# A two-layer block on eight cores: every core writes only 512 rows, and the first half of layer 2 makes keys, values and state alone

**Profile.** One profiled execution on the slowest core, in us unless ns is written; L12 is line 12 of the kernel. 1 busy time (PEld: TensorE's weight loads), 2 busy tenths in 40 slices (PEclk: granted clock), 3 DMA queues, 4 the chain that ended last, 5 costly groups with the idle time before them and its releaser, 6 DMA issues.

```text
span 365.7 us, 6780 instructions; the slowest of 8 cores (358.5 to 365.7 us)
## 1 busy us (share of the span) xinstructions
PE 283.5 (78%) x2647; PEld 205.3 (56%) x2647; DVE 234.9 (64%) x502; ACT 148.8 (41%) x332; POOL 83.3 (23%) x81
## 2 busy tenths in 40 slices
PE   0598789796898989878699998528768718996963
PEld 0345465463555765656487776515767516895952
DVE  2435734756454566886866669585999798544563
ACT  1224433434343665467534455409372620702011
POOL 1200300008410001815604005010747940000000
PEclk9999758789699999989989999876969975998695
DMA  5860000000000000000000000000000000000011
GB/s 128 174 66 1 2 1 0 2 0 2 0 0 2 3 1 2 0 2 0 2 0 4 3 2 2 0 2 0 0 1 2 4 0 0 3 2 2 2 31 30
DMA packets 9792, 4.34 MB, mean 12 GB/s; under 512 B 5024, under 2 KB 9504, under 8 KB 9760
## 3 DMA queue, kind: packets, MB, share of 16 engines
q1 hardware_dynamic: 9760, 3.89, 5.4%
HBM read 3.37 MB, written 0.52 MB: 11 GB/s over the span
## 4 chain that ended last, share of the span: by engine, by line
PE 55%; DVE 31%; ACT 7%; issue 5%; DMA 1%; SPq 0%; DVEq 0%; ACTq 0%
PE ps_all L1501 8%; PE ps_all L1468 8%; PE ps_all L1485 7%; PE ps_all L1217 6%; PE ps_all L1059 5%; DVE terms L1988 3%; DVE nb L2092 3%; DVE cy L1772 3%; PE ps_all L1299 2%; PE ps_all L1535 2%; DVE Tt L1992 2%; DVE gsb L2075 2%; PE ps_all L1134 2%; PE ps_all L1519 2%; PE ps_all L1174 2%
## 5 line engine op out<-in xcount | busy, mean ns | idle before, releaser
L2092 DVE TENSOR_REDUCE nb<-ps_all 128x1 f32<-128x128 f32 (+7 forms) x64 | 45.3, 750 | 21.3 <-PE ps_all L1488 21.2
L1501 PE MATMUL ps_all<-PT,V 128*64 128x128 f32 x576 | 43.8, 302 | 8.9 <-ACT PT L918 8.7
L1970 DVE COPY PT<-ps_all 128x384 f32<-128x384 f32 (+3 forms) x48 | 25.2, 553 | 38.6 <-PE ps_all L1468 38.5
L927 ACT ACTIVATE Pbuf<-ps_all,nb 128x128 f32<-128x128 f32 (+7 forms) x64 | 47.0, 745 | 4.6 <-DVE nb L2092 4.6
L1468 PE MATMUL ps_all<-ident,Pbuf 128*128 128x128 f32 x288 | 47.6, 295 | 1.2 <-ACT Pbuf L927 1.2
L1501 PEld LDWEIGHTS ps_all<-PT,V 128*64 128x64 f32 x576 | 35.7, 151 | 16.7 <-issue 15.7
L918 ACT ACTIVATE PT<-ps_all 128x384 f32<-128x384 f32 (+3 forms) x48 | 22.1, 489 | 53.5 <-PE ps_all L1468 53.3
L1485 PE MATMUL ps_all<-K,Qp 64*128 64x512 f32 (+3 forms) x192 | 41.6, 539 | 0.1
L1468 PEld LDWEIGHTS ps_all<-ident,Pbuf 128*128 128x128 f32 x288 | 33.4, 149 | 8.3 <-issue 5.1
L1485 PEld LDWEIGHTS ps_all<-K,Qp 64*128 64x128 f32 x192 | 16.6, 195 | 16.8 <-issue 15.5
L1299 PE MATMUL ps_all<-St,Qp 128*128 128x32 f32 x64 | 14.1, 307 | 12.6 <-ACT Qp L817 10.0
(11 more groups left out here) (252 smaller groups left out, 551.9 us busy)
## 6 DMA issues: line engine op xcount, KB each, us to landing
X<-in_L_attn_tokens_dram SPq DMA_DIRECT2D x2, 256.0 KB, 3.8
hT<-in_L_ffn_w_dram SPq DMA_DIRECT2D x2, 256.0 KB, 5.6
kqT<-in_L_attn_wv_dram SPq DMA_DIRECT2D x1, 256.0 KB, 4.5
wq_sb<-in_L_attn_wq_dram SPq DMA_DIRECT2D x1, 256.0 KB, 5.2
wk_sb<-in_L_attn_wk_dram SPq DMA_DIRECT2D x1, 256.0 KB, 6.4
wo_sb<-in_L_attn_wo_dram SPq DMA_DIRECT2D x1, 256.0 KB, 6.1
Tt<-unit_dram SPq DMA_DIRECT2D x1, 256.0 KB, 9.0
out_dram<-res SPq DMA_DIRECT2D x1, 256.0 KB, 4.2
```

Source lines behind the costliest of these rows:

```text
L927: act.activation(weights_of(p, hh)[:, 0:W], heads_banks(p, hh)[:, 0:W], ACT.Exp, bias=nb[:, u:u + 1], accum_out=rs[:, u:u + 1]).then_inc(S ...
L1501: ins = pe.matmul(bank(5)[64 * hh:64 * hh + 64, pair * P:(pair + 1) * P], V[:, j, (2 * pair + hh) * E:(2 * pair + hh + 1) * E], turned_wei ...
L1970: v.tensor_copy(turned_weights(p, 0)[:, first * P:last * P], turn_bank(part)[:, 0:(last - first) * P]).then_inc(S("PTa_copied"), 1)
L2092: v.tensor_reduce(nb[:, u:u + 1], heads_banks(p, hh)[:, 0:W], AX.X, ALU.max, negate=True).then_inc(S("max_ready"), 1)
```

**Timings so far.**

- median of three runs: 367.48 us
- the profiled execution's own time: 367.54 us
- its slowest core (5), first to last instruction: 365.7 us (others 358.5 to 365.3)
- TensorE / VectorE / ScalarE / GpSimd busy: 78% / 64% / 41% / 23%
- mean granted TensorE clock of core 5: 0.874

**Task.**

```python
xn = layernorm(x)
x = x + attention(xn) + mixer(xn)          # layer 1: 8 heads of 64, causal softmax over 1024 tokens; gated FFN with a one-token shift
xn = layernorm(x)
x = x + delta_rule(xn) + binarised_ffn(xn) # layer 2
```

```python
state = a * (state - b * (state @ k) k^T) + b * v k^T
out   = o * (rmsnorm(state @ q) @ W_out + b_out) * ramp
```

**Change tried.** The output of a core has 512 rows. The host gives the even core of a pair 512 zero rows followed by the first 512 tokens, and the odd core all 1024 tokens as before; each writes the rows of its tiles 4 to 7. For the even cores the 512 keys ahead must be masked, so all cores get a one-column input `pad` (-1e30 or 0) and for tiles 4 to 7 two more bf16 matmuls of 512 columns per pair. In layer 2 half 0 gives no output any more: its queries (but for the last columns, which half 1's convolution needs), output gates, read terms, FFN, bias and output are dropped. What is left is reordered.

```diff
+            sp.dma_start(pad[:, :], A["pad"]).then_inc(S("w3_loaded"), 16)
...
+            g.wait_ge(S("w3_loaded"), 64)
+            g.tensor_tensor(one_row[:, :], ident[:, 0:1].to_broadcast([P, P]), ident[:, 64:65].to_broadcast([P, P]), ALU.add)
+            g.tensor_copy(pad_row[:, :], pad[:, :].to_broadcast([P, 512])).then_inc(S("causal_set"), 1)
...
+                if tile >= CH:
+                    for hh in range(2):
+                        r = slice(64 * hh, 64 * hh + 64)
+                        pe.matmul(heads_banks(p, hh)[:, 0:512], one_row[r, :], pad_row[r, :], start=False, stop=True)
...
-                 "conv2": 42, "conv1": 43, "conv0": 43, "control": (43, 44), "clamp": 44, "clamp_v": 46,
-                 "sigmoid": {44: (0, 3), 45: (3, 3), 46: (6, 3), 48: (9, 3)}, "alpha": 47, "la": 47, "tokens": {47: 1, 48: 0, 52: 2},
-                 "sums": 49, "roots": 49, "norm": 50, "gam": 49, "dec": 51,
-                 "keys": {53: 1, 54: 0}, "gam_t": 54, "kk": {55: 0, 56: 1, 57: 2, 59: 3}, "solve": 60}
-        SOLVE_ROWS = {61: (1, 2, 3), 62: (4, 5, 6), 63: (7, 8), 64: (9, 10), 65: (11,), 66: (12, 13), 67: (14, 15)}
-        READS = [(0, 0, CH), (1, 0, 2), (1, 2, CH)]
+                 "conv2": 42, "conv1": 43, "conv0": 43, "control": 43, "clamp": 44, "clamp_v": 46,
+                 "sigmoid": {44: (0, 3), 45: (3, 3), 47: (6, 3)}, "alpha": 46, "la": 46, "tokens": {46: 1, 52: 2},
+                 "sums": 48, "roots": 48, "norm": 49, "gam": 49, "dec": 51,
+                 "keys": {53: 1}, "kk": {54: 0, 55: 1, 56: 2, 57: 3}, "solve": 58}
+        SOLVE_ROWS = {59: (1, 2, 3), 60: (4, 5, 6), 61: (7, 8), 62: (9, 10), 63: (11,), 64: (12, 13), 65: (14, 15)}
+        READS = [(1, 0, 2), (1, 2, CH)]
...
 # in f_qkv: of half 0's queries four columns
+                    those_columns = slice(0 if s or i else CH * P - 4, CH * P)
 # in f_conv, f_sums, f_norm, f_sigmoids: in half 0 no i = 0 (queries); f_control(0): 8 columns a tile instead of 136, in one step
```

ScalarE after the attention (whole list; what is taken out are the lines with a minus):

```diff
                 b_first(0)
                 first_root(rstd[:, CH:], ve[:, CH:], rms2[:, CH:], 4)
-                f_hidden(0, (0, 1))
                 f_x1T(1)
-                spread(0, Px[:, :, :], Pc_of(0), "Px_ready", "Pc_ready")
-                f_hidden(0, (2,))
-                act.preload_act_table_set(EXP_LN_TABLE)
                 f_qkv(1)
...
                 f_keys(1)
-                f_hidden(0, (3,))
-                b_mo(0)
+                b_maps(0)
                 b_first(1)
-                b_maps(0)
+                spread(1, Px[:, :, :], Pc_of(1), "Px_ready", "Pc_ready")
                 f_hidden(1, range(FT))
                 act.preload_act_table_set(EXP_LN_TABLE)
                 b_join(1)
```

More of the change, by code:

```diff
@@ L27, in build @@
     TILES = NT
+    OUT_TILES = out.shape[0] // P
     CH = 4
@@ L93, in build @@
         }.items():
-            for i, step in enumerate(steps):
-                shared[step] = (family, len(steps), i)
+            for step in steps:
+                shared[step] = (family, steps)
         def count(name, s):
-            _, per, i = shared.get(name, (name, 1, 0))
-            return s * per + (i + 1)
+            _, steps = shared.get(name, (name, [name]))
+            assert s or name not in last_only
+            earlier = sum(len([x for x in steps if half or x not in last_only]) for half in range(s))
+            now = [x for x in steps if s or x not in last_only]
+            return earlier + now.index(name) + 1
         def S(name):
@@ L742, in f_sigmoids @@
             def f_sigmoids(s, first=0, number=12):
-                for step in range(max(0, first), min(12, first + number)):
-                    i, which = ((1, 0), (0, 0), (1, 1), (0, 1), (1, 2), (0, 2), (3, 0), (3, 1), (3, 2), (2, 0), (2, 1), (2, 2))[step]
+                order = [(1, 0), (0, 0), (1, 1), (0, 1), (1, 2), (0, 2), (3, 0), (3, 1), (3, 2), (2, 0), (2, 1), (2, 2)]
+                if s == 0:
+                    order = [x for x in order if x[0]]
+                wide = CT if s else CTL
+                for i, which in order[first:first + number]:
                     func, bias, scale, x = ((ACT.Exp, 0.0, -1.0, "e"), (ACT.Ln, 1.0, 1.0, "l"), (ACT.Exp, 0.0, -1.0, "s"))[which]
@@ L1390, in after_attention @@
-                b_state(0, 3)
-                f_hidden(1, 1)
-                b_state(0, 4)
-                f_hidden(1, 2)
                 f_hidden(1, 3)
+                for n in range(2, CH * NB):
+                    b_state(0, n)
+                    if n in (4, 6, 8, 10):
+                        b_ffn_out(1, n // 2 - 2)
                 b_y(1)
-                b_state(0, 5)
-                b_ffn_out(1, 0)
-                b_state(0, 6)
-                b_ffn_out(1, 1)
-                b_zy(1, (0,))
@@ L1401, in after_attention @@
-                b_state(0, 7)
-                b_ffn_out(1, 2)
-                b_zy(1, (1,))
-                b_state(0, 8)
-                b_ffn_out(1, 3)
-                b_w(1, 1, (0,))
-                b_state(0, 9)
-                b_w(1, 1, (1,))
-                b_state(0, 10)
-                for g in range(CH):
-                    b_ab(1, 1, (g,))
-                    b_state(0, 11 + g)
-                b_state(0, 15)
-                b_ms(0, 0)
+                b_zy(1)
+                b_w(1, 1)
@@ L1822, in f_sums @@
             def f_sums(s):
-                wait(s, "tok0_copied")
-                for i in range(2):
+                wait(s, "tok0_copied" if s else "tok1_copied")
+                those = slice(0 if s else 1, 2)
+                for i in range(those.start, 2):
                     ins = v.tensor_tensor(sq[:, i, :, :], tok[:, i, :, :], tok[:, i, :, :], ALU.mult)
@@ L2134, in _ @@
             f_tokens(1, (2,))
-            b_pw(0, 0)
             f_gam_t(1)
@@ L2230 @@
     shared["unit_dram"] = _unit()
[L2231 removed]
+    arrays = []
+    for c in range(CORES):
+        own = tokens[c * batches // CORES]
+        first = c % 2 == 0
+        rows = _np.concatenate([_np.zeros_like(own[:half]), own[:half]]) if first else own
+        arrays.append(dict(shared, in_L0_attn_tokens_dram=_np.ascontiguousarray(rows),
+                           pad_dram=_np.full((128, 1), MASKED if first else 0.0, _np.float32)))
     aps = {name[:-5].removeprefix("in_"): nc.dram_tensor(name, a.shape, _mybir.dt.from_np(a.dtype), kind="ExternalInput").ap()
            for name, a in arrays[0].items()}
[L2234 removed]
+    out = nc.dram_tensor("out_dram", (half, d), _mybir.dt.float32, kind="ExternalOutput").ap()
     build(nc, aps, out)
     r = _run(nc, arrays, core_ids=list(range(CORES)))
[L2237 to L2238 removed]
+    return _np.concatenate([r.results[c]["out_dram"] for c in range(CORES)]).reshape(batches, n, d)
```

275 lines of the change are left out of this document (115 added, 160 removed).

**Forecast.** TensorE bounds the wide slots; afterwards VectorE and hand-overs between three engines carry the chain. Terms -10.6 to half 1's normalising, -2.9 front, +12.0 solve, -9.5 rest sum to -11.0: 367.5 becomes 356.5 us, own range 351 to 361, overall 348 to 364.

**After the run.** Run time went down by 2.4%.

The changed kernel takes 358.9 us (median of 4 runs, 358.6 to 359.6) against 367.5 of the kernel before: a ratio of 0.976, 95% interval 0.973 to 0.979. The forecast was 356.5, and the time lies in its range. The profiled execution took 359.15 us, with spans of 351.5 to 357.4 us by core. Two runs in which one die was held at a lower clock, one of e11 (367.8 us) and one of the kernel before (387.6 us), are left out of the times and ratios.

A forecast was written before the change was run, and what follows sets the result against it.

The forecast's parts named there:

- likeliest case: The main forecast, 356.5 us, with VectorE stalled in half 1's solve behind TensorE's gelu wait; chance 0.60, range 351 to 361.
- Masking matmuls: Wide slots: two bf16 mask matmuls per pair cost 0.25 us uncovered, 16 pairs, +4.0; bounds 0 and 16.3.
- Rival three: Mask matmuls cost like full-height fp32 ones, 2.04 us a pair, 28.6 more, 385 us; chance 0.07.
- Projection, turn and slots 21 to 25: Attention slots: half 0's query projection and key turn -1.1, slots 21 to 23 -3.7, slots 24 and 25 -5.8.
- Rival two: Slots shrink less: exponentials and copies are late next, half of slots 21 to 25's 9.5 returns, 361.3 us; chance 0.15.
- End of the attention: Rows move one slot up, so last scaled rows to half 1's moments take 3.7 us instead of 7.7: -4.0.
- Half 1's front: After normalising half 1: projections no longer queue behind half 0's work, -1.9, and a hidden matmul goes, -1.0: -2.9.
- Solve: Half 1's solve: VectorE waits for a state step queued behind a gelu; 30.0 us against 18.0, +12.
- The bound +16: Upper bound of the term for half 1's solve, if TensorE stays at low clock to the end.
- Rival one: In half 1's solve the late gelu is cheap, TensorE's clock rises sooner behind it; about 348.5 us, chance 0.13.
- From `Dt` on: After half 1's solve to the end: 43.6 us against 53.1, -9.5; bounds -14 and -5.
- The table load: Before half 1's first gelu: 1.28 us by the row; rival adds 1.38 for a drain, 357.9 us, chance 0.05.

The follow-up runs named there:

- e11: e5 plus unused matmuls in half 1's front, before its first join, and behind late half 0 and first 14 half 1 state steps; 348.7 us.
- e3: Changed kernel without the masking matmuls of the 512 pad keys; 360.7 us, ratio 0.982.
- e6: Changed kernel with start and rows of half 0's solve one slot later, where the kernel before had them; 361.9 us, ratio 0.984.
- e9: e5 plus four unused fp32 matmuls of 512 columns where TensorE waits ahead of half 1's keys' turns; 349.2 us, ratio 0.948.
- e4: Changed kernel plus seven unused fp32 matmuls of 512 columns where TensorE waits for the first gelu in the solve; 355.5 us, ratio 0.966.
- e1: Changed kernel, TensorE reordered in half 1's solve: third and fourth hidden matmul behind state steps 7 and 8, FFN outputs behind 10 to 13; 349.2 us.
- e2: Changed kernel, ScalarE reordered: the four gelus and their table load ahead of the two spreads; 353.7 us, ratio 0.959.
- e5: Changed kernel with ScalarE's gelus first, their table loaded in idle time, and TensorE's hidden matmuls and FFN outputs behind later state steps; 349.6 us.
- e7: Changed kernel with half 0's query projection, copy and three convolution steps put back, results unused; 364.8 us, ratio 0.992.

**Why the prediction was right, and where its steps were off.**

The time came within 2.4 us of the forecast, with the likeliest case's mechanism in place, but as a sum of errors of both signs. That they cancelled in part is luck.

- *Masking matmuls* (+4.0): 2.5 by e3, for the fifteen pairs of that stretch. The 0.25 a pair was near the 0.22 found. "Nothing covers them" failed: slots 16, 22 and 23 hide theirs. Rival three, a price like fp32, is out.
- *Projection, turn and slots 21 to 25* (-1.1 - 3.7 - 5.8 = -10.6): measured -9.0 - 2.5 = -11.5. The step that was off is VectorE's convolutions in slot 21. I took half of the six, 3.5 us; the middle ones were right (1.16 put, 1.20 in the trace), but the queries' steps were the longer ones of their pairs. Put back, they and the projection cost 5.2 and not 4.1. The others (-6.5) measured -6.3: slots 24 and 25 are shorter by 1.1 and 4.4 on core 0, forecast 1.6 and 4.2. Rival two, that half would be lost, is out.
- *End of the attention* (-4.0): -3.2, with the cause confirmed by e6. One row fits the missing 0.8: a moment step of four elements takes 1.04 us where it took 0.17 in e6.
- *Half 1's front* (-2.9): -1.6. The step that failed is that the keys and kk would keep their length, which the sum took without a word. With half 0's `b_pw` gone (3.68 us ahead of them before), TensorE idles 4.58 us before them instead of 1.64, and they take 1.97 and 1.95. In the kernel before, and with that wait filled in e9, they take 1.26 and 1.47. The front of e9 is 41.7, 3.5 under the kernel before.
- *Solve* (+12): +15.6. The chain of waits was as drawn, engine by engine: a stall of 8.60 us against 8.0 (the terms given for it, 11.8 less 4.3, make 7.5), and 2.1 for the next step against 1.9. The step that failed is the term behind it: rows 3 to 15 with their steps took 19.2 where 15.8 was put. Only the first `b_ffn_out` was put at low clock, and all four ran at it, 2.06 each. e4 shows the clock for 1.7 of these 3.4. The bound +16 had this case; the low clock's rows of before (0.70 in this very stretch) should have given it more weight than an upper end. Rival one, a cheap late gelu, is out: the clock does not rise behind it before 312 us, and e1 shows that it costs 10.
- *From `Dt` on* (-9.5): -9.9. Two errors nearly cancel. Up to the first state step it took 22.2 where 23.5 was put, as `b_y` took 5.33 and not 6.3. The other fifteen steps with the read took 14.5 where 13.1 and 0.5 were put, as only the first six took 0.69 and the next ones 0.92.
- *The table load*: 286.12 to 287.40, and the gelu starts 0.02 later; the activation ahead ended at 286.10. e2 shows the same at 280.24. The 1.38 us for a drain of the Trainium skill (ScalarE: Activation LUTs, What ACT_TABLE_LOAD costs) is in neither place, so that rival is out and the row was right to go by.

Slots 2.4 better, the other four stretches together 5.3 worse: -11.0 became -8.1, or -8.6 by the medians.

**What to carry to other kernels.**

When work is dropped from one half of a pipeline, look at what it used to keep apart: here gelus that had a whole solve to themselves landed in front of it, and one hidden matmul in TensorE's queue, waiting for them, held a state step for which VectorE waited; moving the two that waited, and what follows them, some seven state steps back costs nothing and is worth about as much (9.9 us) as the change itself (8.6). In an engine's order, put what waits for a far engine behind what a near one needs. And price each removed matmul twice: for its time, and for the clock that the idle time behind it costs; useless matmuls in a wait can pay, but the gain is often given back in the next stretch, so each has to be timed whole.

**What the runs showed of the hardware that I had not expected.**

- TensorE stops for 0.9 to 2.0 us at a place set by the count of its instructions, where some 127 small matmuls have run in a row. Thirty-two instructions fewer, all of them more than 50 us earlier, moved the stop from where it is free onto the chain and took back 1.6 us of the 2.5 that they had cost; thirty-two more put a second stop of about 1 us on the chain.
- What one stretch gains the next can give back through the granted clock. In e5 and e9 gains of 2.0 and 1.9 us came with losses of 1.7 and 1.5 in the next stretch. In e5 the loss lies in rows of the same TensorE instructions at the other level; in e9 0.9 of it does, and 0.6 is VectorE's.
- One VectorE operation has two lengths: 0.75 and 1.75 us for the same convolution step, 0.17 and 1.04 for a step on four elements. The long ones start while GpSimd is inside an elementwise instruction of its own (at 150.03 in e7, GpSimd from 149.63; at 232.03 in the changed kernel, GpSimd from 231.96). The short ones start when it is idle, as in e6, or 0.1 us ahead of it (152.63 in e7, GpSimd from 152.75), so GpSimd's work alongside is not enough. Neither is its fill of `St` (231.45 to 232.00), inside which steps on four elements take 0.16 and 0.17. That the instruction which starts first delays the other is a reading of these rows; no run took GpSimd's work away alone.
